# Identity products on TensorE in the waits of the last stages of an eight-core transformer kernel

**Trace summary.** The page is one execution under the profiler, slowest core; times in us unless marked ns, Lnnn a source line. Parts: engine busy times, 40 slices in busy tenths (PEclk is TensorE's granted clock), DMA queues, the critical chain, the costliest instruction groups (busy, mean ns, idle before and its releaser), DMA issues. The chain is left out here.

```text
span 485.3 us, 10505 instructions; the slowest of 8 cores (479.3 to 485.3 us)
## 1 busy us (share of the span) xinstructions
PE 437.8 (90%) x4091; PEld 371.5 (77%) x4091; DVE 317.4 (65%) x668; ACT 209.8 (43%) x447; POOL 125.2 (26%) x210
## 2 busy tenths in 40 slices
PE   7877899999999899999999899998998898789884
PEld 7756788889888788888889789886887667566662
DVE  4676477877878657787877877768311446895331
ACT  5421435636356444636636456362523132205440
POOL 7433024323223422224322223220010115111000
PEclk9977599999999879999999999999989975889996
DMA  4368964866856555376485743947320230000000
GB/s 129 78 171 210 181 171 126 214 188 157 208 162 147 173 140 141 111 173 164 121 223 147 192 116 87 223 122 166 102 88 0 79 118 1 1 1 0 1 10 8
DMA packets 47767, 58.81 MB, mean 121 GB/s; under 512 B 8854, under 2 KB 42342, under 8 KB 47718
## 3 DMA queue, kind: packets, MB, share of 16 engines
q1 hardware_dynamic: 46886, 57.51, 46.4%
q10 hardware_dynamic: 832, 0.63, 0.5%
HBM read 30.28 MB, written 0.20 MB: 63 GB/s over the span
## 5 line engine op out<-in xcount | busy, mean ns | idle before, releaser
L676 DVE TENSOR_REDUCE mx<-psum 100x4 f32<-100x1444 f32 (+1 forms) x72 | 106.5, 1488 | 21.0 <-PE psum L884 21.0
L524 ACT ACTIVATE prob<-psum 128x800 f32<-128x800 f32 x96 | 75.5, 843 | 32.2 <-PE psum L905 32.2
L905 PE MATMUL psum<-qstack,kstack 128*128 128x200 f32 x384 | 60.1, 295 | 1.9 <-ACT prob L524 1.4
L905 PEld LDWEIGHTS psum<-qstack,kstack 128*128 128x128 f32 x384 | 52.3, 199 | 6.4 <-ACT prob L524 5.2
L949 PE MATMUL psum<-e 128*128 128x256 f32 x224 | 55.4, 391 | 0.0
L949 PEld LDWEIGHTS psum<-e 128*128 128x128 f32 x224 | 41.4, 194 | 7.0 <-issue 2.2
L836 PE MATMUL psum<-wctx,cparts 128*128 128x256 f32 (+1 forms) x255 | 45.9, 312 | 0.6 <-issue 0.5
L836 PE MATMUL psum<-cparts,wctx 128*128 128x362 f32 x180 | 39.2, 351 | 1.6 <-DVE klo L647 1.6
L836 PEld LDWEIGHTS psum<-wctx,cparts 128*128 128x128 f32 x255 | 36.7, 195 | 2.2 <-issue 1.1
L923 PE MATMUL psum<-prob,v 128*32 128x100 f32 x1536 | 38.2, 258 | 0.0
L923 PEld LDWEIGHTS psum<-prob,v 128*32 128x32 f32 x1536 | 34.6, 114 | 2.5 <-issue 0.7
(11 more groups left out here) (232 smaller groups left out, 729.8 us busy)
## 6 DMA issues: line engine op xcount, KB each, us to landing
kstack<-khi SPq DMA_DIRECT2D x128, 90.5 KB, 3.5
e<-in_w1T SPq DMA_DIRECT2D x16, 512.0 KB, 4.3
e<-in_w SPq DMA_DIRECT2D x16, 512.0 KB, 6.5
qstack<-qhi SPq DMA_DIRECT2D x128, 50.0 KB, 2.0
ctx<-in_ctxT SPq DMA_DIRECT2D x17, 361.0 KB, 3.9
kstack<-klo SPq DMA_DIRECT2D x64, 90.5 KB, 3.2
qstack<-qlo SPq DMA_DIRECT2D x64, 50.0 KB, 2.0
xs<-in_x SPq DMA_DIRECT2D x1, 1200.0 KB
```

What stands on the lines that cost most here:

```text
L524: nc.scalar.activation(prob[:, mc, 8 * h:8 * h + 8, :].rearrange("p (g j) s -> p g (j s)", g=2), psum[:, 2 * h:2 * h + 2, 0:4 * S], ACT.Ex ...
L676: nc.vector.reduce_max(mx[:, 8 * c + 2 * q + a:8 * c + 2 * (q + heads):2], psum[0:S, q:q + heads, 0:M], AX.X).then_inc(quad_free, 1)
L905: last = nc.tensor.matmul(bank(2 * h + q // 2, 4 * S)[:, 2 * S * (q % 2):2 * S * (q % 2) + 2 * S], kstack[:, b % 2, h, q, chunk[mc]], qsta ...
```

**Timings so far.**

| | us |
|---|---|
| median of 3 runs (lowest, highest) | 487.84 (485.77, 488.69) |
| the profiled execution, device time | 487.08 |
| its span on core 3, the slowest | 485.3 |
| spans of cores 0 to 7 | 484.3, 479.3, 485.0, 485.3, 479.7, 483.9, 483.2, 480.8 |
| busy on core 3: TensorE, VectorE, ScalarE, GpSimd | 437.8, 317.4, 209.8, 125.2 |

**Task.**

```python
x = x + tanh(g_xattn[0]) * L0_xattn(layernorm(x), ctx)      # 16 heads of 16, then relu(o @ W1 + b1) @ W2 + b2
x = x + tanh(g_ffn[0])   * L0_ffn(layernorm(x))             # 256 experts by product keys
x = x + tanh(g_xattn[1]) * L1_xattn(layernorm(x), ctx)      # 8 heads of 64, then o @ Wo + bo
x = x + tanh(g_ffn[1])   * L1_ffn(layernorm(x))

def L0_ffn(h):
    q = (h @ Wq + bq).reshape(B, S, H, 64)
    q = (q - q.mean((0, 1, 2))) / sqrt(q.var((0, 1, 2)) + eps) * bn_gamma + bn_beta   # over all batches
    s0, s1 = l2norm(q[..., :32]) @ k0.T, l2norm(q[..., 32:]) @ k1.T                  # 32 keys each
    top 4 of s0 and of s1, all 16 sums, softmax -> w, idx
    return einsum(up[idx], gelu(einsum(down[idx], h)) * w)

def L1_ffn(x):      # linear in x: all 8 experts
    return einsum("aemn,enh->amh", einsum("amh,ehn->aemn", x, w1), w2)
```

**Modification.** A helper `fill(n, bk)` issues n products of the 128 x 128 fp32 identity with itself into a PSUM bank that nothing else holds at the time. TensorE issues fills at twelve places, 61 in all, from the last step of the first block to the last products, 5 to 12 of them at the larger ones, 2 to 4 at the smaller. Ahead of the last `put_o` TensorE also waits until the last three score banks, one of which is bank 0, have been read. Nothing else is changed.

```diff
--- before.py
+++ after.py
@@ -248,6 +248,11 @@
         def load_context(eng, b, done):
             eng.dma_start(ctx[:, :, 0:M], ctxT[b].rearrange("(k p) m -> p k m", p=128)).then_inc(done, 16)
 
+
+        def fill(n, bk):
+
+            for _ in range(n):
+                nc.tensor.matmul(bank(bk, 128), ident[:], ident[:], start=True, stop=True)
 
         STACKS = 24 * 16
         NFIRST, NLOADED, NMLP, NSELECT = 3 * 16, 3 * 16, 5 * 16, 18
@@ -1113,6 +1118,8 @@
                         values_of(b + 2, 2)
                     if b == B - 2:
                         values(b)
+                    if b == B:
+                        fill(6, 6)
                     if finish:
                         pe.wait_ge(xlo_ready, t + 1)
                         open_tail("gram")
@@ -1168,6 +1175,7 @@
 
             @block.tensor
             def _(pe):
+                fill(5, 6)
                 pe.wait_ge(ones_ready, 1)
                 for k in range(2):
                     last = nc.tensor.matmul(bank(3, 2)[:, k:k + 1], xsum[:, 128 * k:128 * k + 128], ones[0:S, :], start=True, stop=True)
@@ -1194,6 +1202,7 @@
                 pe.wait_ge(bn_step, 6)
                 nc.tensor.matmul(bank(1, 4), samedim[:], spreads[:], start=True, stop=True).then_inc(spread_summed, 1)
                 own_key(1)
+                fill(5, 3)
                 pe.wait_ge(keyd_ready, 4)
                 nc.tensor.transpose(bank(2, 128), keyd[:], ident[:]).then_inc(keyT_full, 1)
 
@@ -1661,6 +1670,7 @@
                     if h == H1 - 1:
                         last.then_inc(pv_full, 1)
 
+                fill(6, 3)
                 for m in range(NB):
                     pe.wait_ge(qn_ready[m], 1)
                     for c in range(4):
@@ -1692,13 +1702,18 @@
 
                 pe.wait_ge(n2_ready, NB)
                 late_expert(LATE[0])
+                fill(12, 5)
                 put_gates(0)
+                fill(2, 5)
                 put_ffn(0)
                 late_expert(LATE[1])
                 put_x3(0)
+                fill(2, 5)
                 pe.wait_ge(own_free, 7)
                 for b in range(NB):
                     queries(b)
+                    if b == 0:
+                        fill(6, 5)
                     for h in range(2):
                         scores(b, h)
                     if b >= 1:
@@ -1724,9 +1739,16 @@
                             if h == 5:
                                 put_x3(b + 1)
                     attend(b, H1 - 1)
+                for h in range(H1 - 3, H1):
+                    k, n = a3(f"s{h}", NB - 1)
+                    pe.wait_ge(a_free[k], n + 1)
+                fill(4, 0)
                 put_o(NB - 1)
+                fill(2, 0)
                 put_y(NB - 1)
+                fill(9, 0)
                 put_x4(NB - 1)
+                fill(2, 0)
                 put_out(NB - 1)
```

**Effect.** Run time went down by 0.85%.

| | before | changed |
|---|---|---|
| device time, median of 20 runs each, us | 489.41 | 484.38 |
| ratio changed / before | | 0.9915 (0.9891 to 0.994) |
| profiled execution: span of the slowest core, us | 485.3 (core 3) | 481.7 (cores 2 and 6) |
| mean granted TensorE clock, lowest and highest core | 0.924, 0.940 | 0.943, 0.964 |

The change gives 0.85%. The medians are those of all 20 runs; the ratio, and all that follows, leaves out the runs in which the cores of one die had a lower clock than the others and took longer.

What follows compares the result with a forecast made beforehand. TensorE's late waits drop its clock to 0.50; past the fills VectorE limits. Core 3: -1.2 - 1.6 - 2.6 + 0.3 = -5.1 us; core 0 about -2.8; slowest core some 3.6 us sooner: 484.2 us, range 480.6 to 487.6.

Steps and rivals of the forecast that it cites:

- The six: In TensorE's 2.24 us wait: overrun it by up to 1 us, but bring the clock up for the stretch from 403 to 414.7.
- The five fills at the head of the second block: Can't start before the block boundary, so add their length, 1.1 us; if the clock stays up, Z products lose about 1.7.
- The five ahead of the transpose: Fills ahead of the transpose at 400.35 still run at the low clock: +2.1 us on the path.
- The gain ahead of `kept`: Second and third block's costs and gains together: `kept`, at 415.94 before, starts 1.2 us earlier.
- VectorE's maxima and marks then limit: Third block ahead of `kept`: done at about 414, they limit once the clock is up; `kept` 1.2 us earlier.
- The first attention scores: The six first score products, 3.75 us, run at the high clock: -1.6 us.
- The end: The 3.65 us projection and 2.04 us product halve on core 3, -1.8 and -0.8; core 0 gains almost nothing there.
- core 0: Has the high clock at the end already, only 1.0 us shorter; gains about 2.8 us and then sets the time.

**Why the prediction was right, and which terms were off.**

The forecast was 484.2 us with faster by over 1% at 0.35 and within 1% at 0.59; the change took 484.38 us, 0.85% faster (0.6 to 1.1%). Below, the end stretch runs from the last `xlo` on VectorE, ahead of the last Gram products, to the last residual; stretches are means of the eight cores of one execution.

**The main cause.** TensorE's granted clock now stays at 1.00 through the key scores and the key projections behind them, at the start of the third block, where it was at 0.50 for most of that time. Six identity products in TensorE's 2.2 us wait for the normalized queries carry most of this. The stretch from the first key scores to `kept`, which keeps the exponentials of the marked expert keys, fell from 12.57 to 8.10 us, 4.5 us where the whole end stretch gained 4.3. With those six alone that stretch was 8.20 us and the end stretch 91.6; with all fills but those six it was 11.58 and 95.2; before it was 12.57 and 96.4, with the change 8.10 and 92.1.

**That it is the clock.** With every fill in its place but only one column wide, the fills took about the same time, the clock was low again through the key scores, and the kernel came out 1.3% slower than without any fill. The Trainium skill, TensorE: Matmul & The Clock Gate, Part 1: The HAM clock gate, says that the array's clock is gated by how busy it has been, with two levels, 1.2 and 2.4 GHz. By that, the trace agrees on the two levels: the same eight instructions of the key scores took 2.01 us at the granted clock of 0.50 and 1.04 at 1.00.

**The six hold the clock, they don't bring it up.** The forecast had them bring it up. In the changed kernel it was back at 1.00 on all eight cores before they began, on core 2 at 405.2 us against 406.1. With only these six left out it was up there too, and fell to 0.50 on all eight cores 0.1 to 1.4 us into the key scores. What helps to bring it up are the five fills ahead of the transpose: in the three kernels that have them at full width the clock was up before the third block's first product on 24 of 24 cores, in the three without any there on 12 of 24. Where it wasn't, the six ran at half speed and it rose 0.4 to 2.3 us into the key scores.

**The costs were read rightly.** The five fills at the head of the second block can't start before the block boundary, which also releases what TensorE waits for, so they add their length: forecast +1.1 us, measured +1.04; taken out, the end stretch is 1.2 us shorter, and the Z products behind them keep the high clock on all cores. The five ahead of the transpose run at the low clock in the main: forecast +2.1, measured +2.0 on the mean, 1.5 to 2.5 by core.

**The gain ahead of `kept` was mis-sized, the largest miss.** The forecast had the second block's and the third block's costs and gains end in `kept` 1.2 us earlier, a figure that it put and didn't add up. From the last `xlo` to `kept` it measured 2.7 us (+1.12 - 1.39 + 2.00 + 0.03 - 4.47). The failed step was "VectorE's maxima and marks then limit: they were done at about 414". That time wasn't VectorE's own pace. The timeline of VectorE on core 3 before shows two waits inside it, both for the norms that TensorE computed at half speed:

```profile
406.31 0.17 DVE L1430 TENSOR_SCALAR n2s<-psum 100x16 f32<-100x16 f32 x1 [2.20 <-PE psum L1671]
...
409.35 0.17 DVE L1430 TENSOR_SCALAR n2s<-psum 100x16 f32<-100x16 f32 x1 [1.10 <-PE psum L1671]
...
413.84 0.11 DVE L1439 MEMSET top<- 100x64 f32 x1
415.94 0.69 DVE L1452 SCALAR_TENSOR_TENSOR kept<-marked,expo 100x512 f32<-100x512 f32 x1 [1.99 <-ACT expo L1365]
```

The third wait, ahead of `kept`, was for an exponential that stood on ScalarE behind a copy of the value products, which TensorE made late as well (1.66 us):

```profile
414.71 0.60 ACT L1369 ACTIVATE v<-psum 128x512 f32<-128x512 f32 x1 [1.66 <-PE psum L1680]
415.20 0.62 ACT L1365 ACTIVATE expo<-cosine 100x512 f32<-100x512 f32 x1
```

And on core 2 after the change, where VectorE runs through from the first norms on:

```profile
409.19 0.17 DVE L1439 TENSOR_SCALAR n2s<-psum 100x16 f32<-100x16 f32 x1 [0.78 <-PE psum L1681]
...
411.05 0.11 DVE L1439 TENSOR_SCALAR n2s<-psum 100x16 f32<-100x16 f32 x1
...
415.60 0.69 DVE L1461 SCALAR_TENSOR_TENSOR kept<-marked,expo 100x512 f32<-100x512 f32 x1
```

Waits of 2.20, 1.10 and 1.99 us became 0.78, none and none: 4.5 of the 4.8 us by which the stretch is shorter between these two cores. The forecast had taken only the last of the three.

**The first attention scores were oversized.** Forecast -1.6 us, since six products fall from 3.75 to 2.07 us; measured -0.43 on the mean of the cores, -0.7 on the five where the clock had been low before. From `qz` on, VectorE also adds `prod`, halves and weighs before its maxima, 3.6 us of its own from 434.33 to 437.92 on the changed kernel, and the exponentials wait for those maxima, so the rest of the shorter products lands in a wait of TensorE: 0.87 us for the exponential.

**The end was read rightly, core by core.** On the four cores that had the low clock there before, core 3 among them, the stretch behind the last `o` fell by 2.6 us (forecast 2.6); on core 0, which had the high clock, by none. On the mean of the cores that is 1.3.

**Who ends last.** The forecast named core 0, with a gain of 2.8 us. It gained 3.5 (95.51 to 91.98) and was not the last: with the end stretch equal on all cores to within 0.4 us, the slowest are the two that came to it latest, at 386.9 and 386.8 us. Ahead of `kept` the forecast missed 1.5 us of gain, at the scores it counted 1.2 us too much; the two nearly cancel. It took 3.6 us (its own figures for core 0 give 3.5 to 3.8) from a median of 487.84 over three runs; over 20 runs that kernel took 489.41, and the gain is 0.85%, some 4.2 us. So that it came within 0.2 us is in part luck.

**What to carry to other kernels.**

Look for the place where a short wait sits right ahead of a long run of products that other engines wait for: here that was one wait of 2.2 us, and six of 61 products in it carried most of the gain. Where the wait is over when the fills can start, as at the head of the second block, or where TensorE isn't waiting, they cost their full length, and at the low clock 1.7 times that (2.34 us for ten instructions against 1.35). Read from the granted clock whether fills raise it or hold it; taking out one group at a time showed it here. When the clock of one engine changes, read every wait of the engines behind it, not only the last one, before calling one of them the limit.

**What the runs showed of the hardware.**

- One-column products didn't do what 128-column ones did. In the kernel with one-column fills TensorE was busy 15.05 of the 16 us from 402 to 418 on core 3, and the mean granted clock there was 0.56.
- The same short wait costs the clock on one core and not on another. With only the six fills of the third block, the Z products behind the same waits of 0.98 and 1.2 us took 3.68 us on core 0 and 5.38 on core 4, in one execution. Why is not shown. A maximum over eight cores meets the bad case more often than one core: before the change four of eight had the slow projection at the end.
- Once low, the clock stayed low through work that kept TensorE busy 11.62 of 14 us (core 3 before, 400 to 414 us, products of 4 to 512 columns with one wait of 2.24 us). With six 128-column products in that wait it was high on every core of four kernels from 2.3 us into the key scores, or earlier, until `kept`; without them it was low for most of that time on every core of two.
